# Projecting q and k of a pair of heads into one PSUM bank and copying both out in one instruction

## The chip, the core and the metric

The kernel runs on one core of a Trainium2 chip. Its engines work side by side and meet at semaphores: TensorE (PE in the rows, its weight loads PEld), VectorE (DVE), ScalarE (ACT), GpSimd (POOL), and SyncE (SP), which issues most DMAs. The metric is the device time of one execution in microseconds (us), as a median of several runs.

## What is computed

One block of a gated Flamingo layer: cross attention from x to a context, and a dense layer in fp8 arithmetic, each scaled by the tanh of a gate. Batch 32, 256 tokens, 512 features, 16 heads of 64.

```python
q = jnp.einsum('bte,hed->bhtd', index, Wq)      # index = layernorm(x)
k = jnp.einsum('bse,hed->bhsd', memory, Wk)     # memory = ctx
v = jnp.einsum('bse,hed->bhsd', memory, Wv)
scores = jnp.einsum('bhtd,bhsd->bhts', q, k) * HEAD ** (-0.5)
scores = jnp.where(causal, scores, neg_inf)
thresh = jax.lax.top_k(scores, k_top)[0][..., -1:]      # k_top = 25 of 256
scores = jnp.where(scores >= thresh, scores, neg_inf)
att = jax.nn.softmax(scores, axis=-1)
out = jnp.einsum('bhts,bhsd->bhtd', att, v)             # then @ W_proj + b_proj
x = x + jnp.tanh(g_xattn[0]) * attention
x = x + jnp.tanh(g_ffn[0]) * fp8_dense(layernorm(x))
```

## The kernel before

The work is cut into units: one unit is a pair of heads of one batch, 8 units (p = 0 to 7) per batch, 256 in all. Every engine has its own program, a hand-written pipeline over the units. While VectorE finds the thresholds of unit u (four rounds of eight maxima each over four tiles of scores, lines 793 and 798), TensorE projects q and k of unit u+1, multiplies the probabilities of unit u-3 by v, computes the scores of a unit ahead, transposes the probabilities of unit u-2 and projects the heads of unit u-4 out; ScalarE copies the results out of PSUM and computes penalties and exponentials of unit u-1; GpSimd subtracts the penalties and scales the probabilities. Work that comes once per batch is spread over the units: v in four pieces (at p = 0, 1, 3, 4), the transposes of the next batch's x (p = 2) and context (p = 5), and the dense layer of the batch before the last (p = 5 and 6).

The first two batches (0 and 1) and the last ones are written out; batches 2 to 29 run in a loop whose body holds two batches, an even one and an odd one. So the loop jumps back 13 times, always ahead of an even batch.

Projections, v, those transposes and the dense layer share two PSUM banks, ps_g[0] and ps_g[1], of 512 fp32 columns each. The list G_ORDER (line 63) gives the order of the uses in a batch; they take the two banks in turn. Before a use TensorE waits, in general() (line 344), until the use two before it has been copied out:

```python
pe.wait_ge(g_free, g_count(it, name) - 2)
```

ScalarE copies each use out in the same order and counts g_free up. q and k are two uses. In project_qk (line 358) q takes one bank and k the other, 12 matmuls of 256 columns each (line 354: four chunks of 128 features, each as high by high, low by high and high by low part). In empty_qk (line 579) ScalarE waits for q, copies its 256 columns to q_pair, waits for k and copies its 256 columns to k_pair. score (line 401) reads both of them one unit later. Since q and k are separate uses, the k projection of p = 2 follows the second piece of v (p = 1) by two places, so it takes the bank that this piece filled.

After a k copy ScalarE goes on, at p = 0 to 5, with copy_head (lines 634 and 635, it waits for the product with v, line 459); at p = 6 it first casts xt_hi (line 577), then copies the head, casts ct_hi and copies the scores (lines 592 and 594). GpSimd needs those casts for the low parts xt_lo and ct_lo (lines 936 and 940), which the projections at p = 7 wait for. The copy of the transposed probabilities to prob_t (lines 623 and 625) is what the product with v waits for.

Of the kernel before, what the change touches and what calls it, by code (L numbers as in the profile page):

```python
# [27 lines left out]
P = 128  # L28
BATCH, T, E = 32, 256, 512
# [4 lines left out]
TT = T // P  # L34
# [25 lines left out]

G_ORDER = [("q", 0), ("k", 0), ("v", 0, 0),
           ("q", 1), ("k", 1), ("v", 0, 1),
           ("q", 2), ("k", 2), ("tx", 0), ("tx", 1),
           ("q", 3), ("k", 3), ("v", 1, 0),
           ("q", 4), ("k", 4), ("v", 1, 1),
           ("q", 5), ("k", 5), ("tc", 0), ("tc", 1), ("ft",), ("q", 6), ("k", 6),
           ("fm", 0), ("fm", 1),
           ("q", 7), ("k", 7)]  # L70
G_PER_IT = len(G_ORDER)
G_BEFORE = 2 * TT + 2
PEELED = 2


# [18 lines left out]
def has_use(it, name):  # L94
    if name[0] in ("ft", "fm"):
        return has_batch(it, -2)
    if name[0] in ("tx", "tc"):
        return has_batch(it, 1)
    if name[0] in ("q", "k"):
        return has_unit(it, name[1] + 1)  # L100
    return has_batch(it, 0)


def g_before(it):

    if static(it):
        return G_BEFORE + sum(has_use(i, n) for i in range(it) for n in G_ORDER)
    return it * G_PER_IT + (g_before(PEELED) - PEELED * G_PER_IT)


def g_count(it, name):

    n = 1 + sum(has_use(it, x) for x in G_ORDER[:G_ORDER.index(name)])
    return g_before(it) + n
# [11 lines left out]
def program(nc, x, ctx, g_xattn, g_ffn, wq, wk, wv, w_proj, b_proj, kern, s_in, s_kern, bias, out):  # L126
    es = ExitStack()
    with es:
        def sb(name, shape, dt=F32):
            return es.enter_context(nc.sbuf_tensor(name, shape, dt))  # L130
# [16 lines left out]
        xt_hi, xt_lo = sb("xt_hi", [P, EC, T], F32R), sb("xt_lo", [P, EC, T], F32R)  # L147
        ct_hi, ct_lo = sb("ct_hi", [P, EC, T], F32R), sb("ct_lo", [P, EC, T], F32R)

        q_pair = sb("q_pair", [P, 2, T])  # L150
        k_pair = sb("k_pair", [P, 2, T])
        v_half = sb("v_half", [P, 2, TT, E])
        scores = sb("scores", [P, 2, S_LEN])
        rest = sb("rest", [P, S_LEN])
# [51 lines left out]
        g_full, g_free = sem("g_full"), sem("g_free")  # L206
# [134 lines left out]
        def _(pe):  # L341
            first_bank = [0]

            def general(it, name):

                pe.wait_ge(g_free, g_count(it, name) - 2)
                return ps_g[g_bank(it, first_bank[0], name)]

            def project(bank, w, xs_hi, xs_lo, pair):

                for c in range(EC):
                    cols = slice(pair * P, (pair + 1) * P)
                    for n, (a, b) in enumerate(((w_hi[w], xs_hi), (w_hi[w], xs_lo), (w_lo[w], xs_hi))):
                        last = nc.tensor.matmul(bank[:, 0:T], a[:, c, cols], b[:, c, :],  # L354
                                                start=(c == 0 and n == 0), stop=(c == EC - 1 and n == 2))
                return last

            def project_qk(it, p):

                nxt = (p + 1) % PAIRS  # L360
                bank = general(it, ("q", p))
                if static(it) and it == 0 and nxt % 2 == 0 and nxt > 0:
                    pe.wait_ge(w_split, W_CHUNKS.index(("k", nxt // 2)) + 1)
                if nxt == 0:
                    pe.wait_ge(x_split, it + 2)
                project(bank, "q", xt_hi, xt_lo, nxt).then_inc(g_full, 1)
                bank = general(it, ("k", p))
                if nxt == 0:
                    pe.wait_ge(c_split, it + 2)
                project(bank, "k", ct_hi, ct_lo, nxt).then_inc(g_full, 1)  # L370

            def project_v(it, half, chunk):

# [27 lines left out]
            def score(it, p):  # L401

                u = PAIRS * it + p
                if not has_unit(it, p + 1) or p == 0:
                    pe.wait_ge(g_free, g_before(it) if p == 0 else g_count(it, ("k", p - 1)))
                if has_unit(it, p - 1):
                    pe.wait_ge(scores_copied, 2 * u)
                pe.sem_inc(pe_passed, 1)
# [102 lines left out]
            pe.wait_ge(g_free, 2 * TT - 1)  # L511
            pe.wait_ge(x_split, 1)
            pe.wait_ge(w_split, 1)
            project(ps_g[0], "q", xt_hi, xt_lo, 0).then_inc(g_full, 1)
            pe.wait_ge(g_free, 2 * TT)
            pe.wait_ge(c_split, 1)
            pe.wait_ge(w_split, 2)
            project(ps_g[1], "k", ct_hi, ct_lo, 0).then_inc(g_full, 1)

            def body(it, parity):  # L520
                first_bank[0] = g_first(it, parity)
# [40 lines left out]
        def _(act):  # L562
            first_bank = [0]

            def copy_to(dst):
                def put(bank):
                    nc.scalar.copy(dst, bank).then_inc(g_free, 1)  # L567
                return put

            def empty(it, name, put, cols=slice(0, 512), dt=F32):  # L570

                act.wait_ge(g_full, g_count(it, name))
                put(ps_g[g_bank(it, first_bank[0], name)][:, cols].bitcast(dt))
# [5 lines left out]
            def empty_qk(it, p):  # L579
                u = PAIRS * it + p  # L580
                if has_unit(it, p - 1):
                    act.wait_ge(scores_done, 2 * u)
                empty(it, ("q", p), copy_to(q_pair[:, (p + 1) % 2, :]), slice(0, T))
                empty(it, ("k", p), copy_to(k_pair[:, (p + 1) % 2, :]), slice(0, T))

            def copy_scores(it, p):
                u = PAIRS * it + p
# [85 lines left out]
            nc.scalar.activation(gate_t[:], gates[:], ACT.Tanh).then_inc(gates_done, 1)  # L673
            act.wait_ge(consts_done, N_CONSTS)
            act.wait_ge(g_full, 2 * TT + 1)
            copy_to(q_pair[:, 0, :])(ps_g[0][:, 0:T])
            act.wait_ge(g_full, 2 * TT + 2)
            copy_to(k_pair[:, 0, :])(ps_g[1][:, 0:T])
            act.wait_ge(scales_done, 2)

            def empty_tokens(it, kind, t, dst):
# [434 lines left out]
```

## Time and profile before

| | us |
|---|---|
| median of 3 runs (lowest to highest) | 2468.09 (2465.7 to 2472.57) |
| the profiled execution, its own time | 2474.7 |
| span of the profiled execution, first to last instruction | 2472.2 |

| engine | busy us | share of the span |
|---|---|---|
| TensorE, matmuls | 2267.7 | 92% |
| VectorE | 2223.4 | 90% |
| GpSimd | 1777.6 | 72% |
| ScalarE | 1749.3 | 71% |

The durations used further down come from that one profiled execution. A busy share is a mean over stages with different limits; what one step is worth is read from the waits around it. In the groups by line, the time after the second bar is the idle time of the engine just before these instructions, and behind it what ended that idle time. In the rows in order of time, a bracket at the end gives the idle time before an instruction and what ended it; instructions overlap at their ends, so that the next one starts before the last one's time is over.

### The profile page before, as it was taken

To read this page: it belongs to the slowest core of one execution; us is meant where nothing else is said; L and a number is where in the kernel's file an instruction comes from. 1 tells how busy PE (TensorE), PEld (TensorE's weight loads), DVE (VectorE), ACT (ScalarE), POOL (GpSimd) and SP (SyncE) were. 2 spreads that over 40 slices of the span, in tenths; PEclk is the share of its full clock that TensorE was granted. 3 is DMA by queue.
4 is the path that set the end of the run, shared out by engine and by line. 5 is a ranking of instruction groups with operands and counts; after the bars stand their busy time and mean duration, and the time that the engine had idled before them with its cause. 6 is when DMAs were issued, how large, how long until landed. Compare 5 with 4: busy or idle time off the path is not lost.

```text
span 2472.2 us, 69132 instructions
## 1 busy us (share of the span) xinstructions
PE 2267.7 (92%) x19968; PEld 1935.4 (78%) x19968; DVE 2223.4 (90%) x11307; ACT 1749.3 (71%) x5558; POOL 1777.6 (72%) x2767
## 2 busy tenths in 40 slices
PE   6879999999999999999999999999999999999994
PEld 5768878788787888778788787887878888788882
DVE  6998999989899999999989898999989989899994
ACT  5756777776677776777767777776767767777773
POOL 4656777767677777777767677777777767677776
PEclk8989999999999999999999999999999999999997
DMA  4221222222222222222222222222222222222222
GB/s 144 99 99 52 95 89 95 70 95 85 90 81 93 78 95 79 95 79 95 78 87 86 96 78 89 85 88 86 95 79 87 86 87 86 88 87 86 79 72 75
DMA packets 80978, 215.72 MB, mean 87 GB/s; under 512 B 7088, under 2 KB 13872, under 8 KB 80560
## 3 DMA queue, kind: packets, MB, share of 16 engines
q10 hardware_dynamic: 35712, 130.04, 15.9%
q1 hardware_dynamic: 44848, 80.62, 9.7%
q8 instruction: 199, 3.26, 0.6%
q14 instruction: 219, 1.79, 0.2%
HBM read 189.66 MB, written 20.97 MB: 85 GB/s over the span
## 4 chain that ended last, share of the span: by engine, by line
PE 45%; DVE 28%; ACT 10%; issue 9%; POOL 7%; ACTq 1%; DMA 0%; DVEq 0%; POOLq 0%; another core or an unknown queue 0%; SPq 0%
PE ps_g L354 18%; DVE rest L798 12%; DVE top L793 12%; PE ps_g L380 10%; PE ps_y L480 5%; PE ps_x L459 4%; PE ps_s L415 3%; POOL prob L966 2%; PE ps_t L436 2%; POOL prob L921 1%; ACT prob L615 1%; ACT prob L604 1%; DVE bn L807 1%; DVE res L896 1%; POOL ct_lo L940 1%
## 5 line engine op out<-in xcount | busy, mean ns | idle before, releaser
L793 DVE MAX8 top<-rest 128x8 f32<-128x256 f32 (+3 forms) x3072 | 759.4, 309 | 0.0
L921 POOL TENSOR_SCALAR prob<-prob,row_inv 128x256 f32<-128x256 f32 (+3 forms) x1024 | 411.5, 421 | 480.1 <-DVE row_inv L776 475.3
L798 DVE MATCH_REPLACE8 rest<-top,rest 128x256 f32<-128x256 f32 (+3 forms) x2048 | 609.8, 308 | 0.0
L615 ACT ACTIVATE prob<-prob,max_bias 128x256 f32<-128x256 f32 (+3 forms) x1024 | 428.4, 428 | 216.7 <-POOL prob L966 216.5
L966 POOL TENSOR_TENSOR prob<-scores,prob 128x320 f32<-128x320 f32 x512 | 438.9, 878 | 80.3 <-ACT prob L604 80.2
L793 DVE MAX8 top<-scores 128x8 f32<-128x256 f32 (+3 forms) x1024 | 258.8, 312 | 155.5 <-ACT scores L592 152.7
L480 PE MATMUL ps_y<-w_out,head_hi 128*128 128x512 f32 x1024 | 382.3, 414 | 5.9 <-DVE res L875 3.9
L354 PE MATMUL ps_g<-xt_hi,wq_hi 128*128 128x256 f32 x1024 | 305.6, 298 | 83.4 <-ACT dense L689 34.3
L604 ACT ACTIVATE prob<-scores,thr_bias 128x256 f32<-128x256 f32 (+3 forms) x1024 | 357.1, 431 | 9.1 <-DVE thr_bias L802 9.1
L354 PE MATMUL ps_g<-ct_hi,wk_hi 128*128 128x256 f32 x1024 | 298.9, 292 | 53.1 <-ACT v_half L567 30.0
L798 DVE MATCH_REPLACE8 rest<-top,scores 128x256 f32<-128x256 f32 (+3 forms) x1024 | 304.7, 308 | 0.0
L354 PE MATMUL ps_g<-ct_lo,wk_hi 128*128 128x256 f32 x1024 | 295.1, 288 | 3.6 <-issue 3.6
L354 PE MATMUL ps_g<-xt_lo,wq_hi 128*128 128x256 f32 x1024 | 294.2, 287 | 0.0
L354 PE MATMUL ps_g<-xt_hi,wq_lo 128*128 128x256 f32 x1024 | 294.1, 287 | 0.0
L354 PE MATMUL ps_g<-ct_hi,wk_lo 128*128 128x256 f32 x1024 | 293.2, 286 | 0.0
L354 PEld LDWEIGHTS ps_g<-xt_hi,wq_hi 128*128 128x128 f32 x1024 | 199.6, 195 | 111.8 <-issue 42.1
L567 ACT COPY k_pair<-ps_g 128x256 f32<-128x256 f32 x256 | 95.3, 372 | 237.6 <-PE ps_g L354 234.6
L957 POOL TENSOR_TENSOR head_lo<-head_raw,head_hi 128x256 fp32r<-128x256 f32 x256 | 198.6, 776 | 73.2 <-ACT head_raw L635 70.7
L354 PEld LDWEIGHTS ps_g<-ct_hi,wk_hi 128*128 128x128 f32 x1024 | 200.8, 196 | 63.2 <-ACT v_half L567 34.5
L459 PE MATMUL ps_x<-prob_t,v_half 128*64 128x128 f32 x3072 | 226.2, 283 | 8.8 <-ACT prob_t L625 5.1
L480 PEld LDWEIGHTS ps_y<-w_out,head_hi 128*128 128x128 f32 x1024 | 194.5, 190 | 40.1 <-issue 6.7
L380 PE MATMUL ps_g<-wv_hi,ct_hi 128*128 128x512 f32 x512 | 214.8, 420 | 0.0
(107 smaller groups left out, 5809.8 us busy)
## 6 DMA issues: line engine op xcount, KB each, us to landing
w_out<-w_out_kept ACTq DMA_DIRECT2D x248, 512.0 KB, 3.3
x_in<-in_x SPq DMA_DIRECT2D x32, 512.0 KB, 4.1
x_in<-in_ctx SPq DMA_DIRECT2D x32, 512.0 KB, 4.2
res<-in_x SPq DMA_DIRECT2D x32, 512.0 KB, 3.3
out<-res SPq DMA_DIRECT2D x32, 512.0 KB, 2.9
w_out_kept<-w_out SPq DMA_DIRECT2D x8, 512.0 KB, 3.8
w_out_raw<-in_L_xattn_W_proj SPq DMA_DIRECT2D x8, 256.0 KB, 4.7
res<-in_L_xattn_Wq SPq DMA_DIRECT2D x3, 512.0 KB, 6.6
```

The lines of the kernel that those rows point to most:

```text
L354: last = nc.tensor.matmul(bank[:, 0:T], a[:, c, cols], b[:, c, :], start=(c == 0 and n == 0), stop=(c == EC - 1 and n == 2))
L380: last = nc.tensor.matmul(bank[:, :], a[:, c, keys], b[:, c, cols], start=(c == 0 and n == 0), stop=(c == EC - 1 and n == 2))
L459: last = nc.tensor.matmul(dst, v_half[:, pair // 4, chunk, cols], blocks[:, first:second + 1:second - first, :], start=(slot < 4), stop=(s ...
L480: last = nc.tensor.matmul(ps_y[t][:], head[:, b, tokens], w_out[:, b, part, :], start=(pair == 0 and n == 0), stop=(pair == PAIRS - 1 and ...
L567: nc.scalar.copy(dst, bank).then_inc(g_free, 1)
L604: nc.scalar.activation(prob[:, b, P_AT[j]:P_AT[j] + WIDTH[j]], scores[:, b, S_AT[j]:S_AT[j] + WIDTH[j]], ACT.Relu, bias=thr_bias[:, b, j:j ...
L615: nc.scalar.activation(at, at, ACT.Exp, bias=max_bias[:, b, j:j + 1], scale=SCALE, accum_out=row_sum[:, b, j:j + 1]).then_inc(exp_done, 1)
L793: found[j] = step(nc.vector.max(top[:, b, j, 8 * r:8 * r + 8], tile(scores, b, j) if r == 0 else tile(rest, None, j)))
L798: found[j] = step(nc.vector.match_replace(tile(rest, None, j), top[:, b, j, 8 * r:8 * r + 8], tile(scores, b, j) if r == 0 else tile(rest, ...
L921: return nc.gpsimd.tensor_scalar(out_, in_, a, b, ALU.mult, ALU.mult)
L957: nc.gpsimd.tensor_tensor(head_lo[:, b, :], head_raw[:], head_hi[:, b, :].bitcast(F32), ALU.subtract).then_inc(head_split, 1)
L966: nc.gpsimd.tensor_tensor(at, scores[:, b, lo:hi], at, ALU.subtract).then_inc(kept_done, 1)
```

## The change

q and k of a pair become one use of the bank ring, named "qk". Both are projected into one bank, q into columns 0 to 255 and k into columns 256 to 511, with one wait for the bank ahead of q and one count of g_full behind k. ScalarE waits once and copies all 512 columns in one instruction to a new tile qk_pair, of which q_pair and k_pair are now the two halves. G_ORDER has 19 entries in place of 27, and the first projections ahead of the loop change in the same way. All matmuls, their order and their operands stay.

```diff
-G_ORDER = [("q", 0), ("k", 0), ("v", 0, 0),
-           ("q", 1), ("k", 1), ("v", 0, 1),
-           ("q", 2), ("k", 2), ("tx", 0), ("tx", 1),
-           ("q", 3), ("k", 3), ("v", 1, 0),
-           ("q", 4), ("k", 4), ("v", 1, 1),
-           ("q", 5), ("k", 5), ("tc", 0), ("tc", 1), ("ft",), ("q", 6), ("k", 6),
+G_ORDER = [("qk", 0), ("v", 0, 0),
+           ("qk", 1), ("v", 0, 1),
+           ("qk", 2), ("tx", 0), ("tx", 1),
+           ("qk", 3), ("v", 1, 0),
+           ("qk", 4), ("v", 1, 1),
+           ("qk", 5), ("tc", 0), ("tc", 1), ("ft",), ("qk", 6),
            ("fm", 0), ("fm", 1),
-           ("q", 7), ("k", 7)]
+           ("qk", 7)]
...
-        q_pair = sb("q_pair", [P, 2, T])
-        k_pair = sb("k_pair", [P, 2, T])
+
+        qk_pair = sb("qk_pair", [P, 2, 2 * T])
+        q_pair, k_pair = qk_pair[:, :, 0:T], qk_pair[:, :, T:2 * T]
...
-                        last = nc.tensor.matmul(bank[:, 0:T], a[:, c, cols], b[:, c, :],
+                        last = nc.tensor.matmul(bank[:, at:at + T], a[:, c, cols], b[:, c, :],
...
-                bank = general(it, ("q", p))
+                bank = general(it, ("qk", p))
...
-                project(bank, "q", xt_hi, xt_lo, nxt).then_inc(g_full, 1)
-                bank = general(it, ("k", p))
+                project(bank, "q", xt_hi, xt_lo, nxt)
                 if nxt == 0:
                     pe.wait_ge(c_split, it + 2)
-                project(bank, "k", ct_hi, ct_lo, nxt).then_inc(g_full, 1)
+                project(bank, "k", ct_hi, ct_lo, nxt, T).then_inc(g_full, 1)
...
-                empty(it, ("q", p), copy_to(q_pair[:, (p + 1) % 2, :]), slice(0, T))
-                empty(it, ("k", p), copy_to(k_pair[:, (p + 1) % 2, :]), slice(0, T))
+                empty(it, ("qk", p), copy_to(qk_pair[:, (p + 1) % 2, :]))
...
-            copy_to(q_pair[:, 0, :])(ps_g[0][:, 0:T])
-            act.wait_ge(g_full, 2 * TT + 2)
-            copy_to(k_pair[:, 0, :])(ps_g[1][:, 0:T])
+            copy_to(qk_pair[:, 0, :])(ps_g[0][:])
```

How the instructions stand, TensorE in the odd batch of the loop at p = 2, the last q matmuls and the first k matmuls. ps_g0 and ps_g1 are the two banks; in brackets stands the semaphore that an instruction waits for. Before:

```order
L354 MATMUL ps_g1<-xt_hi,wq_hi 128x256
L354 MATMUL ps_g1<-xt_lo,wq_hi 128x256
L354 MATMUL ps_g1<-xt_hi,wq_lo 128x256
L346 REGISTER_ALU
L354 MATMUL ps_g0<-ct_hi,wk_hi 128x256 [waits g_free]
L354 MATMUL ps_g0<-ct_lo,wk_hi 128x256
```

and now:

```order
L355 MATMUL ps_g0<-xt_hi,wq_hi 128x256
L355 MATMUL ps_g0<-xt_lo,wq_hi 128x256
L355 MATMUL ps_g0<-xt_hi,wq_lo 128x256
L355 MATMUL ps_g0<-ct_hi,wk_hi 128x256
L355 MATMUL ps_g0<-ct_lo,wk_hi 128x256
```

The first k matmul has no wait for a bank any more, and the register step that made that wait's value is gone; k goes to q's bank.

ScalarE in the odd batch at p = 6, from the copies of q and k to the first copy of the scores. Before:

```order
L572 REGISTER_ALU [waits scores_done]
L567 COPY q_pair<-ps_g1 128x256 [waits g_full]
L572 REGISTER_ALU
L567 COPY k_pair<-ps_g0 128x256 [waits g_full]
L577 CAST xt_hi<-xt 128x1024
L634 CAST head_hi<-ps_x 128x256 [waits av_done,head_split,proj_done]
L635 COPY head_raw<-ps_x 128x256
L652 DMA w_out<-w_out_kept 128x1024 [waits proj_done]
L577 CAST ct_hi<-ct 128x1024
L591 REGISTER_ALU [waits kept_done]
L592 COPY scores<-ps_s0 128x320 [waits scores_done]
```

and now:

```order
L571 REGISTER_ALU [waits scores_done]
L566 COPY qk_pair<-ps_g0 128x512 [waits g_full]
L576 CAST xt_hi<-xt 128x1024
L632 CAST head_hi<-ps_x 128x256 [waits av_done,head_split,proj_done]
L633 COPY head_raw<-ps_x 128x256
L650 DMA w_out<-w_out_kept 128x1024 [waits proj_done]
L576 CAST ct_hi<-ct 128x1024
L589 REGISTER_ALU [waits kept_done]
L590 COPY scores<-ps_s0 128x320 [waits scores_done]
```

Two copies of 256 columns, each behind its own wait, have become one of 512 columns behind one wait; what follows stands as it did.

## Rows read from the trace of the kernel before

**Rows 1.** The page: busy us (share of the span) per engine, chain that ended last.

```profile
PE 2267.7 (92%) x19968; PEld 1935.4 (78%) x19968; DVE 2223.4 (90%) x11307; ACT 1749.3 (71%) x5558; POOL 1777.6 (72%) x2767
...
PE 45%; DVE 28%; ACT 10%; issue 9%; POOL 7%; ACTq 1%; DMA 0%; DVEq 0%; POOLq 0%; another core or an unknown queue 0%; SPq 0%
```

**Rows 2.** Groups by line: shapes xcount | busy us, mean ns | idle before, its releasers.

```profile
L354 PE MATMUL ps_g<-ct_hi,wk_hi 128*128 128x256 f32 x1024 | 298.9, 292 | 53.1 <-ACT v_half L567 30.0 <-POOL ct_lo L940 21.2 <-issue 1.9
...
L793 DVE MAX8 top<-scores 128x8 f32<-128x256 f32 (+3 forms) x1024 | 258.8, 312 | 155.5 <-ACT scores L592 152.7 <-DVE w_ffn L848 0.2
...
L567 ACT COPY k_pair<-ps_g 128x256 f32<-128x256 f32 x256 | 95.3, 372 | 237.6 <-PE ps_g L354 234.6
...
L567 ACT COPY v_half<-ps_g 128x512 f32<-128x512 f32 x128 | 72.1, 563 | 2.2 <-PE ps_g L380 2.2
...
L921 POOL TENSOR_SCALAR prob<-prob,row_inv 128x256 f32<-128x256 f32 (+3 forms) x1024 | 411.5, 421 | 480.1 <-DVE row_inv L776 475.3
...
L776 DVE RECIPROCAL row_inv<-row_sum 128x4 f32<-128x4 f32 x256 | 42.6, 167 | 3.5 <-ACT prob L615 3.5
```

**Rows 3.** Who waited for whom: us in total, times, longest us.

```profile
PE ps_g L354 <- ACT v_half L567: 30.0, 21, 4.7
```

**Rows 4.** TensorE in order of time (start us, us): k matmuls behind v_half's copy.

```profile
43.71 0.58 PE L354 MATMUL ps_g<-ct_hi,wk_hi 128*128 128x256 f32 x1 [4.72 <-ACT v_half L567]
...
289.94 0.39 PE L354 MATMUL ps_g<-ct_hi,wk_hi 128*128 128x256 f32 x1 [1.38 <-ACT v_half L567]
...
1332.64 0.39 PE L354 MATMUL ps_g<-ct_hi,wk_hi 128*128 128x256 f32 x1 [1.38 <-ACT v_half L567]
...
1334.06 0.28 PE L354 MATMUL ps_g<-ct_hi,wk_lo 128*128 128x256 f32 x1
1334.27 0.88 PE L459 MATMUL ps_x<-prob_t,v_half 128*64 128x128 f32 x12
...
2300.37 0.39 PE L354 MATMUL ps_g<-ct_hi,wk_hi 128*128 128x256 f32 x1 [1.25 <-ACT v_half L567]
```

**Rows 5.** VectorE in order of time, batch 17, start of p = 2.

```profile
1336.51 1.01 DVE L793 MAX8 top<-scores 128x8 f32<-128x256 f32 x4 [1.11 <-ACT scores L592]
```

**Rows 6.** ScalarE in order of time, batch 17, from p = 1 to p = 2.

```profile
1332.02 0.56 ACT L567 COPY v_half<-ps_g 128x512 f32<-128x512 f32 x1
1332.49 0.58 ACT L623 COPY prob_t<-ps_t 128x512 f32<-128x512 f32 x1
1332.97 0.37 ACT L625 COPY prob_t<-ps_x 128x256 f32<-128x256 f32 x1
1333.23 0.38 ACT L567 COPY q_pair<-ps_g 128x256 f32<-128x256 f32 x1
...
1335.27 0.37 ACT L634 CAST head_hi<-ps_x 128x256 fp32r<-128x256 f32 x1 [0.52 <-PE ps_x L459]
```

**Rows 7.** ScalarE in order of time, batch 15, p = 6.

```profile
1219.93 0.37 ACT L567 COPY k_pair<-ps_g 128x256 f32<-128x256 f32 x1
1220.20 1.05 ACT L577 CAST xt_hi<-xt 128x1024 fp32r<-128x1024 f32 x1
...
1222.62 0.45 ACT L592 COPY scores<-ps_s 128x320 f32<-128x320 f32 x1
```

**Rows 8.** VectorE in order of time, batch 15, start of p = 6.

```profile
1223.21 1.01 DVE L793 MAX8 top<-scores 128x8 f32<-128x256 f32 x4 [2.11 <-ACT scores L592]
```

**Rows 9.** GpSimd in order of time, batch 15, p = 6.

```profile
1224.12 1.71 POOL L966 TENSOR_TENSOR prob<-scores,prob 128x320 f32<-128x320 f32 x2 [1.24 <-ACT prob L604]
...
1228.10 2.39 POOL L940 TENSOR_TENSOR ct_lo<-ct,ct_hi 128x1024 fp32r<-128x1024 f32 x1
```

**Rows 10.** TensorE in order of time, batch 15, p = 7.

```profile
1230.64 0.36 PE L354 MATMUL ps_g<-ct_hi,wk_hi 128*128 128x256 f32 x1 [0.70 <-POOL ct_lo L940]
```

**Rows 11.** TensorE in order of time, first matmul after two of the loop's returns.

```profile
939.65 0.38 PE L354 MATMUL ps_g<-xt_hi,wq_hi 128*128 128x256 f32 x1 [1.81 <-issue]
...
1237.82 0.58 PE L354 MATMUL ps_g<-xt_hi,wq_hi 128*128 128x256 f32 x1 [3.47 <-issue]
```

More of the change, by code:

```diff
@@ L58 @@
 WIDTH = {j: ROWS * (j + 1) for j in TILES}
-G_ORDER = [("q", 0), ("k", 0), ("v", 0, 0),
-           ("q", 1), ("k", 1), ("v", 0, 1),
-           ("q", 2), ("k", 2), ("tx", 0), ("tx", 1),
-           ("q", 3), ("k", 3), ("v", 1, 0),
-           ("q", 4), ("k", 4), ("v", 1, 1),
-           ("q", 5), ("k", 5), ("tc", 0), ("tc", 1), ("ft",), ("q", 6), ("k", 6),
+G_ORDER = [("qk", 0), ("v", 0, 0),
[4 more added lines that the diff above has]
+           ("qk", 5), ("tc", 0), ("tc", 1), ("ft",), ("qk", 6),
            ("fm", 0), ("fm", 1),
-           ("q", 7), ("k", 7)]
+           ("qk", 7)]
 G_PER_IT = len(G_ORDER)
-G_BEFORE = 2 * TT + 2
+G_BEFORE = 2 * TT + 1
 PEELED = 2
@@ L98, in has_use @@
         return has_batch(it, 1)
-    if name[0] in ("q", "k"):
+    if name[0] == "qk":
         return has_unit(it, name[1] + 1)
@@ L347, in general, with project @@
                 return ps_g[g_bank(it, first_bank[0], name)]
-            def project(bank, w, xs_hi, xs_lo, pair):
+            def project(bank, w, xs_hi, xs_lo, pair, at=0):
                 for c in range(EC):
@@ L404, in score @@
                 if not has_unit(it, p + 1) or p == 0:
-                    pe.wait_ge(g_free, g_before(it) if p == 0 else g_count(it, ("k", p - 1)))
+                    pe.wait_ge(g_free, g_before(it) if p == 0 else g_count(it, ("qk", p - 1)))
                 if has_unit(it, p - 1):
@@ L513, in _ @@
             pe.wait_ge(w_split, 1)
-            project(ps_g[0], "q", xt_hi, xt_lo, 0).then_inc(g_full, 1)
-            pe.wait_ge(g_free, 2 * TT)
+            project(ps_g[0], "q", xt_hi, xt_lo, 0)
             pe.wait_ge(c_split, 1)
             pe.wait_ge(w_split, 2)
-            project(ps_g[1], "k", ct_hi, ct_lo, 0).then_inc(g_full, 1)
+            project(ps_g[0], "k", ct_hi, ct_lo, 0, T).then_inc(g_full, 1)
             def body(it, parity):
```

## Prediction

> **What bounds the kernel now.** I read the page's shares first, then the groups by line, then single waits in order of time. No engine is full: TensorE is busy 92% of the span and VectorE 90%, and the chain that ended last is 45% TensorE and 28% VectorE [rows 1]. So the two pass the lead to each other, and only waits that hold the leader count. Below, p is the pair of heads (0 to 7) in a batch; the loop body holds two batches, an even and an odd one.
>
> The groups by line show where the change can act [rows 2]. The first k matmul of a projection has 53.1 us of idle time before it, 30.0 us of that ended by the copy of v_half. Moving a 256-column half out of the bank takes 372 ns, a 512-column bank 563 ns. VectorE's first maximum of a unit waits 155.5 us in all, nearly always for the copied scores: those are the places where TensorE or ScalarE leads.
>
> In time, the 30.0 us fall at 21 places [rows 3], and fifteen of them are one pattern: at p=2 of every odd batch from batch 3 to 29, and of batch 30, TensorE sits idle 1.25 to 1.42 us before the first k matmul. The first, a middle one and the last stand in [rows 4]; the rest read the same. The cause is the rotation of the two banks: k needs the bank which v_half's second chunk filled, and ScalarE empties that late, after the exponentials. VectorE does wait at that moment: its scores are 1.11 us late [rows 5]. So this idle time is on the path. In the even batch TensorE itself is late after the loop's jump back, and the wait hardly shows.
>
> **Part 1: k no longer waits for v_half's copy.** In the changed kernel q and k are one use of the bank ring, so the k matmuls have no wait for a bank, and q's wait is for the pair before. The 1.38 us go, but not all of it is gained. Right behind k, TensorE multiplies by v, and that waits for prob_t, which ScalarE copies just after v_half. Now: v_half's copy starts at 1332.02 and takes 0.56, k starts at 1332.64, times-v at 1334.27 [rows 4, 6]. After: k has long ended (1332.64 less 1.38, plus the 1.63 from k's start to times-v, is 1332.89), prob_t's second part ends at 1332.97 + 0.37 = 1333.34, and times-v starts some 0.06 later, as k did after v_half's copy (1332.58 to 1332.64). That is 1333.40 in place of 1334.27: 0.87 us. The first matmul after an idle stretch takes 0.39 instead of 0.28 [rows 4], so I take 0.82. Does VectorE follow? Its wait there is 1.11 us, more than 0.82, so all of it arrives, and 0.3 us of wait is left. Behind it in p=3 to p=7 every engine hangs on this step or on VectorE, so all move up together. Fifteen times 0.82 is 12.3 us. The bounds: 0 (if GpSimd, which is still scaling the probabilities of the unit before, holds the next step) and 1.11 each, 16.7 us, VectorE's whole wait.
>
> The fifteen waits add up to 20.8 us, so the other six of the 21 make up 30.0 - 20.8 = 9.2 us. The largest, 4.72 us at 43.71 [rows 4], is in batch 0, where the weights are still being split by ScalarE and VectorE; I take 1 us from all six, bounds 0 and 9.2, nearer to 0 because more than half belongs to that start.
>
> **Part 2: one copy of 512 columns in place of two of 256.** In a row of copies the next starts 0.47 us after a 512-column one (1332.02 to 1332.49) and 0.26 to 0.27 after a 256-column one (1332.97 to 1333.23, 1219.93 to 1220.20) [rows 6, 7]. Two halves occupy ScalarE for 0.53, one bank for 0.47: 0.06 saved per unit, 256 times, 15 us. But ScalarE is busy 71% [rows 1] and sits idle 237.6 us before k's copy [rows 2]: q's copy was done while k was still being multiplied, so it cost nothing, and the saving is worth nothing. What counts is the time from the last k matmul to ScalarE's next step: 0.27 before, 0.47 after, 0.20 later.
>
> The trace shows q's copy at 1333.23, inside k's matmuls of 1332.64 to 1334.06 [rows 4, 6], so the two banks were used at once. The Trainium skill (PSUM — Partial Sum Buffer, "PSUM bank collisions raise a hardware error") says that two engines may not use one bank and the same partitions at a time, which speaks against a shared bank: the early copy of q is not merely left out, it would be forbidden. If the rule did not hold and q's half could leave early, the 6.2 us below would be 0 and the sum -13.3.
>
> Where does 0.20 show? At p=0 to 5 the next step is head_hi's cast, which waits 0.52 us for TensorE's times-v [rows 6]: covered, with 0.32 to spare. Without that cover every unit would pay, which is a rival below. At p=6 there is no cover: the copy is followed back to back by xt_hi (1219.93, 1220.20), two head copies, ct_hi and the scores at 1222.62, for which VectorE waits 2.11 us [rows 7, 8]; for the penalties at the end of the same string GpSimd waits 1.24 us, and its ct_lo, which follows without a pause [rows 9], ends the 0.70 us wait of k at p=7 [rows 10]. So the path to VectorE and the one to TensorE both get 0.20 later. At p=7 the copy delays the penalties by another 0.20; their users, the exponentials, are needed only by VectorE's last round, and VectorE's inverse waits for them 3.5 us in the whole span [rows 2]. So 0.20 once per batch, in the 31 batches that prepare a next one: 6.2 us lost. Bounds: 0 and 0.40 each, 12.4 us.
>
> **Part 3: nothing on other queues moves.** The DMAs, the GpSimd and VectorE programs keep their order. The other bank waits get no stricter: each use still waits for the use two before it, and the uses are now fewer, with q and k as one. q at p=3 still waits for the first xt copy, at p=7 for the first dense copy. ScalarE and TensorE lose some waits and register steps, which run beside matmuls.
>
> **Sum.** -12.3 - 1.0 + 6.2 = -7.1 us. The profiled execution took 2474.7 us (span 2472.2), which is 6.6 above the median of the runs and 2.1 above the slowest of them, so I put the difference on the median: 2468.1 - 7.1 = 2461.0 us. A measurement of this kernel can tell about 0.3% from no change, 7.4 us; the forecast lies just inside, at 0.29%.
>
> **Rivals.**
> *A, the loop's return decides.* Each of the thirteen returns to the loop's start leaves TensorE idle for a time that no engine ends: short ones like 1.81 us, long ones like 3.47 us [rows 11]; I count seven short and six long. The change takes waits and register steps out of the loop body, so the place at which the engine's next block of instructions is asked for shifts against the jump. All long would be 7 x 1.66 = +11.6, 2472.6 us; all short 6 x 1.66 = -10.0, 2451.0 us. For it: nothing in the work differs between a short and a long return. Against: the change is a few instructions in a body of thousands. The Trainium skill (Runtime: NRT & Kernel Launch, "Instruction fetch mechanics") says that a taken branch out of the fetched window waits for a fetch of the target's page; the idle time in [rows 11] agrees with such a stall, and by that rule these two ends are the ones to expect.
> *B, the gain of part 1 is lost again* because GpSimd (busy 72%, [rows 1]) is late at p=2 and the following steps: only part 2 remains, +6.2, 2474.3 us, inside 0.3%. For it: GpSimd starts its scaling only when VectorE has its inverse, which does not move. Against: this scaling waits 480.1 us for VectorE, 1.9 per unit [rows 2], so GpSimd has room to catch up within one unit.
> *C, slower: the late copy is paid in every unit.* If head_hi's 0.52 us of idle time [rows 6] is not there, for instance because the freed TensorE runs times-v earlier, every one of the 256 units pays 0.20: +51, less the 13.3 gained, 2506 us. It decides from the point at which times-v ends less than 0.47 us after the last k matmul where the cast now starts 0.37 + 0.52 = 0.89 after k's copy does [rows 2, 6]. Against: times-v itself takes 0.88 [rows 4] and can't start before k ends, so this would need a copy much dearer than v_half's.
> *D, the whole wait of VectorE goes* (1.11, part 1's upper bound) and p=6 hides its 0.20: -16.7 - 1.0, 2450.4 us.
>
> **How the numbers follow.** Forecast as summed, with its small terms a little off: 0.55. A long 0.10, A short 0.12, B 0.10, C 0.04, D 0.09. The forecast's own spread of some 5 us, from the returns and the unsure terms, puts about 0.35 of its 0.55 inside 0.3% and 0.20 beyond; A short and D are faster; A long and B lie inside, together with a fifth of their weight past the other side. Faster 0.40, within 0.3% 0.51, slower 0.09. The range that holds 8 in 10 goes from just above A's and D's lower ends to A's upper end: 2452 to 2472.
>
> **What would show each step.** Part 1: no k matmul waits for v_half any more; at p=2 of odd batches a new wait of about 0.7 us stands before times-v, ended by prob_t, and VectorE's wait there falls from 1.11 to some 0.3. Part 2: 256 copies of about 563 ns in place of 512 of 372; ScalarE's busy time falls by some 46 us (256 times 2 x 0.372 - 0.563); head_hi's wait shrinks from 0.52 to about 0.32; VectorE's wait at p=6 stays near 2.1 while the stretch from the last k matmul to its start grows by 0.2. Wrong would be: a head_hi without a wait (C), an odd p=2 with as late scores as before (B), or a total that follows the idle times at the thirteen returns rather than these waits (A).

## The result, and the profile after

| | us |
|---|---|
| before, median of 4 runs (lowest to highest) | 2470.33 (2465.7 to 2473.34) |
| after, median of 4 runs (lowest to highest) | 2450.41 (2449.3 to 2453.58) |
| ratio after to before, 95% interval | 0.9922 [0.9909, 0.9935] |
| profiled execution of after, its span | 2450.76, 2448.9 |

The changed kernel is faster by 0.8%, beyond the forecast of 2461.0 us and just below the range's low end of 2452. The groups of runs further down had the kernel before beside them, at medians of 2470.5 to 2474.6 us, but not the changed kernel; so a difference of some 3 us to its 2450.4 says little. The page of after, as in [rows 1], then its groups, which answer to [rows 2]:

```profile
PE 2250.7 (92%) x19937; PEld 1924.0 (79%) x19968; DVE 2224.9 (91%) x11307; ACT 1724.5 (70%) x5302; POOL 1773.5 (72%) x2767
...
L566 ACT COPY qk_pair<-ps_g 128x512 f32<-128x512 f32 x256 | 150.3, 587 | 350.8 <-PE ps_g L355 348.5
...
L789 DVE MAX8 top<-scores 128x8 f32<-128x256 f32 (+3 forms) x1024 | 258.8, 312 | 130.9 <-ACT scores L590 127.8
...
L355 PE MATMUL ps_g<-ct_hi,wk_hi 128*128 128x256 f32 x1024 | 295.5, 289 | 19.8 <-POOL ct_lo L936 19.8
...
L459 PE MATMUL ps_x<-prob_t,v_half 128*64 128x128 f32 x3072 | 225.3, 282 | 28.5 <-ACT prob_t L623 28.4
```

The idle time before the first k matmul is down from 53.1 to 19.8 us, all of it now for ct_lo; a wait for prob_t stands before the product with v; VectorE's wait for scores fell by 24.6 us. Batch 17 at p = 2 in order of time, TensorE, ScalarE and VectorE, against [rows 4 to 6]:

```profile
1319.39 0.28 PE L355 MATMUL ps_g<-ct_hi,wk_lo 128*128 128x256 f32 x1
1320.40 0.88 PE L459 MATMUL ps_x<-prob_t,v_half 128*64 128x128 f32 x12 [0.73 <-ACT prob_t L623]
```

```profile
1319.98 0.37 ACT L623 COPY prob_t<-ps_x 128x256 f32<-128x256 f32 x1
1320.24 0.59 ACT L566 COPY qk_pair<-ps_g 128x512 f32<-128x512 f32 x1
1321.40 0.37 ACT L632 CAST head_hi<-ps_x 128x256 fp32r<-128x256 f32 x1 [0.57 <-PE ps_x L459]
```

```profile
1322.64 1.01 DVE L789 MAX8 top<-scores 128x8 f32<-128x256 f32 x4 [0.23 <-ACT scores L590]
```

Part 1 reads as forecast: k runs through, times-v starts 0.05 us after prob_t's second part ends (1320.35), and VectorE waits 0.23 us in place of 1.11. Now p = 6 of batch 15 on ScalarE and VectorE, against [rows 7, 8]:

```profile
1208.49 0.59 ACT L566 COPY qk_pair<-ps_g 128x512 f32<-128x512 f32 x1 [0.33 <-PE ps_g L355]
1208.97 1.05 ACT L576 CAST xt_hi<-xt 128x1024 fp32r<-128x1024 f32 x1
```

```profile
1211.98 1.01 DVE L789 MAX8 top<-scores 128x8 f32<-128x256 f32 x4 [2.33 <-ACT scores L590]
```

The cast follows the copy by 0.48 us in place of 0.27, and VectorE waits 2.33 in place of 2.11: part 2's 0.2 us. The last difference is in the returns of the loop, [rows 11]. TensorE's waits ahead of the projections that no engine ends, before and then after (us in total, times, longest us):

```profile
PE ps_g L354 <- issue: 37.5, 22, 3.5
```

```profile
PE ps_g L355 <- issue: 28.3, 22, 2.2
```

Six of 13 returns were long before (2.87 to 3.48 us), seven short. After the change all 13 are short (1.58 to 2.19).

Where the 23.3 us between the two spans lie, from the starts of VectorE's first maxima in each unit, as means over batches 2 to 29:

| from unit to unit | before, us | after, us | times | change, us |
|---|---|---|---|---|
| odd batch, p = 1 to 2 | 8.66 | 7.78 | 14 | -12.3 |
| even batch, p = 1 to 2 | 9.00 | 8.45 | 14 | -7.7 |
| odd batch, p = 7 to the next batch | 12.67 | 12.12 | 14 | -7.7 |
| all batches, p = 5 to 6 | 9.69 | 9.90 | 28 | +5.9 |
| the rest (start, first and last two batches, end) | | | | -1.5 |

The first and fourth lines are the forecast's parts 1 and 2. The second and third, -15.4 us, it did not have: the third is the loop's return, the second comes one unit and a half behind it.

### The profile page after: what moved, and what is told of

It is laid out like the page before. It is cut to its first block, busy times and chain, and to the rows that moved or that the text cites. A ratio compares the mean times of both kernels' runs of the same rounds, so it can differ in the third digit from the quotient of the medians.

```text
span 2448.9 us, 68366 instructions
## 1 busy us (share of the span) xinstructions
PE 2250.7 (92%) x19937; PEld 1924.0 (79%) x19968; DVE 2224.9 (91%) x11307; ACT 1724.5 (70%) x5302; POOL 1773.5 (72%) x2767
## 3 DMA queue, kind: packets, MB, share of 16 engines
q8 instruction: 199, 3.26, 0.6%
## 4 chain that ended last, share of the span: by engine, by line
PE 47%; DVE 27%; ACT 10%; issue 8%; POOL 7%; ACTq 1%; DMA 0%; DVEq 0%; POOLq 0%; another core or an unknown queue 0%; SPq 0%
PE ps_g L355 19%; DVE rest L794 12%; DVE top L789 11%; PE ps_g L380 9%; PE ps_y L480 6%; PE ps_x L459 4%; PE ps_s L415 4%; PE ps_t L436 2%; POOL prob L962 2%; DVE bn L803 1%; POOL prob L917 1%; ACT prob L602 1%; ACT prob L613 1%; ACT prob_t L621 1%; PE ps_g L388 1%
## 5 line engine op out<-in xcount | busy, mean ns | idle before, releaser
L566 ACT COPY qk_pair<-ps_g 128x512 f32<-128x512 f32 x256 | 150.3, 587 | 350.8 <-PE ps_g L355 348.5
L355 PE MATMUL ps_g<-ct_hi,wk_hi 128*128 128x256 f32 x1024 | 295.5, 289 | 19.8 <-POOL ct_lo L936 19.8
L459 PEld LDWEIGHTS ps_x<-prob_t,v_half 128*64 128x64 f32 x3072 | 163.3, 137 | 75.2 <-ACT prob_t L623 47.0
```

The source lines that it names most:

```text
L355: last = nc.tensor.matmul(bank[:, at:at + T], a[:, c, cols], b[:, c, :], start=(c == 0 and n == 0), stop=(c == EC - 1 and n == 2))
L459: last = nc.tensor.matmul(dst, v_half[:, pair // 4, chunk, cols], blocks[:, first:second + 1:second - first, :], start=(slot < 4), stop=(s ...
```

## Experiments on the two parts

**The copy.** One more copy of 256 columns, ahead of the real one, at p = 6 alone; then at p = 0 to 5 alone.

```diff
+                if p == 6:          # second kernel: p < 6
+                    act.wait_ge(g_full, g_count(it, ("qk", p)))
+                    nc.scalar.copy(spare[:], ps_g[g_bank(it, first_bank[0], ("qk", p))][:, 0:T])
                 empty(it, ("qk", p), copy_to(qk_pair[:, (p + 1) % 2, :]))
```

> The changed kernel with one more copy of 256 columns of the pair's bank into a spare tile, ahead of the real one, at p=6 alone (once in each batch). Theory (at p=6 ScalarE's chain sets VectorE's start, so the 512-column copy costs its 0.2 us there): one copy of 256 columns more, 0.27 us to the next step, times 31 batches is +8.4 us, 2459 +-2 us, VectorE's wait ahead of p=6's following unit grows from 2.34 by 0.27 us. Rival (ScalarE has slack there, and p=6's 0.2 us in the two traces came from elsewhere): within 2 us of 2450.

> The changed kernel with one more copy of 256 columns of the pair's bank, ahead of the real one, at p=0 to p=5 of every batch (192 copies) and not at p=6. Theory (at p=0 to 5 ScalarE has 0.5 us to spare behind the pair's copy, as the prediction had it): within 4 us of 2450. Rival C (a later copy is paid in every unit): 192 x 0.27 = +52 us, 2502. Where scores are late at one of the six places, its share is 32 x 0.27 = 8.6 us.

At p = 6: 2460.53 us, +10.1 on the changed kernel. Its step from p = 5 to 6 is 10.18 in place of 9.90, which over 31 batches is 8.7; 0.9 is a later start. At p = 0 to 5: 2453.18, +2.8 with a start 1.1 later; 192 copies cost nothing that shows. So ScalarE sets the end at p = 6 and not at p = 0 to 5 (p = 7 was not tried): part 2 as forecast, rival C falls.

**k's wait, at every p.** The wait for the use just before is put back, the single copy stays. 250 instructions of waits already met (two waits to one instruction) ahead of TensorE's first work keep the code's place.

```diff
+            for _ in range(500):
+                pe.wait_ge(consts_done, 1)
             pe.wait_ge(consts_done, N_CONSTS)
...
+                pe.wait_ge(g_free, g_count(it, ("qk", p)) - 1)
                 project(bank, "k", ct_hi, ct_lo, nxt, T).then_inc(g_full, 1)
```

> The changed kernel, where k's matmuls wait again until the use of the general bank just before (v's half in odd and even batches at p=2) has been copied out: part 1 alone is undone, the single copy of 512 columns stays. The code is moved by 250 instructions so that the border ahead of the loop's branch stays where the changed kernel has it (56 instead of 58). Theory (the wait was worth 0.88 us in each of 15 odd batches, all of it kept): +13 us, 2463 +-3 us, VectorE's wait ahead of the first maxima of odd batches at p=2 goes from 0.2 back to 1.1 us, the returns stay short. Rival (the wait's end is given back at the next unit, as rival B had it): within 3 us of 2450.

2505.43 us. The 250 instructions delayed VectorE's first scores from 29.67 to 49.62 us, so 20.0 of the +55.0 are theirs. The other 35 are nearly three times the 13 expected: p = 2 of odd batches waits 1.11 us again, and 8 of 13 returns are long again. The wait does more than part 1.

**k's wait at p = 2 alone**, with not one instruction more or less on TensorE:

```diff
+                if p == 2:
+                    pe.wait_ge(g_free, g_count(it, ("qk", p)) - 1)
```

> The changed kernel, where k's matmuls wait for the copy of the general bank's use just before (v's half) at p=2 alone. TensorE has as many instructions as in the changed kernel, ahead of the loop and in it, so all of its code lies where it did. So far the kernels in which k waits again at every p had long returns (19 of 39 in three traces), those in which it doesn't had none (0 of 65 in five traces with the code's border near the branch). Theory 2 (TensorE's wait at p=2, some 55 us ahead of the branch, is what makes returns long, through the lateness of all that follows): part 1 undone (+13 us) and long returns, 5 to 8 of 13: 2470 to 2480 us. Rival (it is k's wait at p=7, the last one ahead of the branch, that does): part 1 undone alone, 2463 +-3 us, all returns short.

2469.90 us (0.9996 [0.9986, 1.0006] to the kernel before), and all 13 returns short, as the rival had it, but at a price of 19.5 in place of 13. VectorE in an odd and an even batch, 17 and 16:

```profile
1333.76 0.55 DVE L791 MAX8 top<-scores 128x8 f32<-128x256 f32 x2 [1.12 <-ACT scores L592]
...
1260.24 0.55 DVE L791 MAX8 top<-scores 128x8 f32<-128x256 f32 x2 [1.53 <-ACT scores L592]
```

and batch 16 in the changed kernel:

```profile
1250.02 0.55 DVE L789 MAX8 top<-scores 128x8 f32<-128x256 f32 x2 [1.06 <-ACT scores L590]
```

Odd batches lose 0.88 (8.66 against 7.78), and even ones 0.36 (8.81 against 8.45). With 0.87 in batch 30 that is 14 x 0.88 + 14 x 0.36 + 0.87 = 18.2; a start 1.1 later makes up the rest of the 19.2 between the two spans. The 0.36 rests on one profile of the changed kernel: e4, e5, e8 and e16 further down, also without the wait and with short returns, take 8.57 to 8.68 there. So the wait costs an even batch 0.13 to 0.36, and part 1 is worth 15 to 18 us. With the wait, an even batch's scores are never less than 1.09 us late; in the changed kernel they are 0.23 to 1.55 late, as the return leaves it. Part 1 pays in the even batches too, once a return is short.

## Experiments on the loop's return

TensorE's instructions arrive by a queue of their own, q8 on the page (199 packets, 3.26 MB: pieces of 16 KB). Near a branch the trace has one packet for the piece behind the loop's end, which is not needed, and one for the branch's target, as the count of instructions has it. The first theory was that the code's place against the borders of the pieces decides the returns. The numbers of instructions to a border, there and below, are estimates from the packets' times and a count of TensorE's instructions.

**The place of the code.** The kernel before, moved by 236 instructions; the changed one by 20; the changed one with a non-blocking wait and met waits in the loop, so that it stands as the one before; the changed one moved by 142.

```diff
+            for _ in range(472):    # 40 in e2_after_moved
+                pe.wait_ge(consts_done, 1)
             pe.wait_ge(consts_done, N_CONSTS)
```

```diff
# e8_after_place_of_before
+                pe.wait_ge(g_free, g_count(it, ("qk", p)) - 2)
                 project(bank, "k", ct_hi, ct_lo, nxt, T).then_inc(g_full, 1)
...
+                    if p < 7 and has_batch(it, -2) and has_batch(it, 2) and not static(it):
+                        for _ in range(2):
+                            pe.wait_ge(consts_done, 1)
                     if p < 7 and has_unit(it, p - 2):
                         turn_prob(it, p, 2)
```

> The kernel before, with 472 waits that are already met (two to an instruction) put ahead of TensorE's first work, where it stands idle until 8.6 us: every later TensorE instruction lies 236 places further on, and nothing else changes. By the traces TensorE's instructions come in pieces of 16 KB; the last border of a piece lies about 78 instructions ahead of the loop's branch in the kernel before, and about 58 ahead of it in the changed kernel. This kernel has the 58 of the changed one. Theory 1 (the place of the code decides whether a return is long): all 13 returns are short (TensorE idle under 2.3 us), the 6 or 7 long ones of about 3.2 us are gone, and the time falls from 2470 to 2455..2460 us although q and k are copied apart as before. Rival (the returns became short because the changed kernel waits less or copies less): 2470 +-3 us, the long returns stay. Odd batches still wait 1.1 us at p=2 by both.

> The changed kernel with 40 such waits (20 instructions) ahead of TensorE's first work: the last border of a piece of code lies about 78 instructions ahead of the loop's branch again, as in the kernel before. Theory 1: about half of the 13 returns are long again, 2450 becomes 2460..2465 us, with p=2 and p=6 of every batch as in the changed kernel. Rival: 2450 +-3 us, all returns short.

> The changed kernel whose code stands as in the kernel before: k's wait is back but for a count that has been passed long before (it never blocks), 14 more instructions with waits that are already met stand in the loop (one ahead of the transposes of probabilities in each of p=0 to 6) and 2 ahead of it, so that the last border of a piece lies 78 instructions ahead of the loop's branch and the first 44 behind its target (78 and 46 in the kernel before). Theory 1 (the place of the code alone decides the returns): some 6 of 13 returns are long as before, 2450 becomes 2460 to 2466 us. Rival (the returns are short because k no longer waits for v's copy, wherever the code lies): all 13 short, 2450 to 2454.

> The changed kernel moved on by 142 instructions (waits that are already met, where TensorE stands idle in the first two batches), so that the last border lies about 200 instructions ahead of the loop's branch, far ahead of the load of w_out, and the first about 160 behind its target. By 20 instructions the move in e2_after_moved gave a second stall of 0.9 to 1.9 us behind every return, where only 28 instructions stand between the target and the first border. Theory (a return pays for the pieces it needs at once: the target's, then the next one if the first is soon used up): first stall as now, 1.6 to 2.2 us, no second one (now 0.3 to 0.7 in 9 of 13), 2445 to 2450. Rival (the stalls depend on something else than the distance to the borders): long returns or second stalls somewhere, 2455 to 2480.

The first: 2489.98 us, of which 16.5 are a later start (first scores at 47.40 in place of 30.90); without them 2473.5, as the kernel before in the same runs (2473.57), with 5 long returns. The third: 2454.13, +3.7, of which 2.6 are a later start, and no long return. So the theory falls twice: the place of the changed kernel doesn't shorten the returns of the one before, and the place of the one before doesn't lengthen those of the changed one.

The second, 2481.78 us, is 31.4 slower than the changed kernel without one long return. Its price is another: behind every return stands a second stall of 0.87 to 1.91 us. The step from p = 7 to the next batch is 1.46 longer than in the changed kernel and that from p = 1 to 2 of even batches 0.66, together 29.7 us. One return of it:

```profile
489.54 0.38 PE L355 MATMUL ps_g<-xt_hi,wq_hi 128*128 128x256 f32 x1 [1.54 <-issue]
...
492.48 0.39 PE L355 MATMUL ps_g<-xt_lo,wq_hi 128*128 128x256 f32 x1 [1.50 <-issue]
```

About 28 instructions lie between its branch target and the next border; they are used up before the next piece arrives: its packet runs from 490.1 to 491.3 us, and TensorE is idle from 491.0 to 492.5. The fourth has some 160 there: 2443.77, -6.6 on the changed kernel although it starts 2.6 later, and no second stall. The place of the code is worth tens of us, but it isn't what the change altered.

**The wait at p = 7.** It is the last projection ahead of the branch. k's first matmul there also waits for ct_lo, which does hold TensorE (0.70 us in [rows 10]). Three kernels add one wait to the changed one, each of them met long before; the fourth is the kernel before with the bank's wait taken earlier.

```diff
                 if nxt == 0:
                     pe.wait_ge(c_split, it + 2)
+                if p == 7:          # e11_k_waits_at_7
+                    pe.wait_ge(g_free, g_count(it, ("qk", p)) - 1)
+                if p == 7:          # e16_met_wait_at_7
+                    pe.wait_ge(g_free, g_count(it, ("qk", p)) - 3)
+                if p == 7:          # e18_other_wait_at_7
+                    pe.wait_ge(scores_copied, 2 * (PAIRS * it + p) - 5)
```

```diff
# e19_before_bank_first
+                if nxt == 0:
+                    k_bank = general(it, ("k", p))
                 project(bank, "q", xt_hi, xt_lo, nxt).then_inc(g_full, 1)
-                bank = general(it, ("k", p))
+                bank = k_bank if nxt == 0 else general(it, ("k", p))
```

> The changed kernel, where k's matmuls wait for the use just before (the second feed-forward matmul's copy) at p=7 alone, the last projection ahead of the loop's branch; that copy is done by then, so the wait itself costs nothing. The loop has 2 instructions more, the code ahead of it 2. Theory 2 (p=2's wait makes returns long): all 13 short, 2450 +-3 us. Rival (p=7's wait makes them long): 5 to 8 of 13 long, 2458 to 2466 us, with p=2 as in the changed kernel.

> The changed kernel with a wait of k's matmuls at p=7 for a count of copied banks that was reached two uses earlier, so it never holds. The program puts it on an instruction of its own ahead of k's first matmul, and the wait for ct_lo, which does hold TensorE 0.7 us there, stays on the matmul as in the changed kernel. Ahead of the loop and in it there are as many instructions as in e11_k_waits_at_7 (+2 and +2). Theory 3 (a return is long where the wait for ct_lo stands on an instruction of its own, a register's sum or a bare wait, ahead of the matmul, so that TensorE's sequencer stops there and comes later to what lies behind the branch): all 13 returns short, 2450 +-3 us. Rival (4 instructions more, or one more wait at that place, make them long): 4 to 8 long, 2458 to 2470 us.

> The changed kernel with another wait of k's matmuls at p=7: for the scores' copies of three units earlier, met long before. Its count needs a register of its own; the program puts the wait for ct_lo on the instruction that works the register out and this wait on the matmul, instruction for instruction as in e11_k_waits_at_7, with no wait for a bank in it. Theory 3: long returns as in e11_k_waits_at_7, 4 to 8 of 13, 2458 to 2470 us. Rival (the copy of the bank just before is what k waits for near the branch): all short, 2450 +-3 us.

> The kernel before, q and k copied apart as ever, but at p=7 the wait for k's bank is taken ahead of q's matmuls, not between q's and k's. The copy it waits for is done some 4 us ahead of the branch, when TensorE starts q, so nothing starts later; but the wait for ct_lo, which in the kernel before stands on an instruction of its own, then is the only one of k's first matmul and stands on the matmul. Theory 3: all 13 returns short, the odd batches' wait at p=2 and the copies as before, -11 to -15 us, 2457 to 2461. Rival (the single copy or the missing wait at p=2 has a part in the short returns): long returns as before, 2470 +-3 us.

How the first k matmul of p = 7 stands in the odd batch, in e18_other_wait_at_7 and then in the changed kernel (semaphores waited for in brackets; c_split counts ct_lo):

```
L371 REGISTER_ALU [waits c_split]
L355 MATMUL ps_g<-ct_hi,wk_hi 128x256 [waits scores_copied]
```

```
L355 MATMUL ps_g<-ct_hi,wk_hi 128x256 [waits c_split]
```

In these programs a matmul keeps one wait, and a second one goes to an instruction ahead of it. In the kernel before, the bank's wait stayed on the matmul, and the one for ct_lo got an instruction of its own: the trace has its record (line 369) 1.96 us ahead of the branch at 635.8 us.

| kernel | wait for ct_lo at p = 7 | long returns | median, us |
|---|---|---|---|
| before | ahead of the matmul | 6 of 13 | 2470.3 |
| e1_before_moved | ahead | 5 of 13 | 2490.0 |
| e3_k_waits_again | ahead | 8 of 13 | 2505.4 |
| e11_k_waits_at_7 | ahead | 6 of 13 | 2465.9 |
| e18_other_wait_at_7 | ahead | 8 of 13 | 2470.1 |
| after | on the matmul | 0 of 13 | 2450.4 |
| e16_met_wait_at_7 | on the matmul | 0 of 13 | 2453.2 |
| e19_before_bank_first | on the matmul | 0 of 13 | 2465.9 |

Counting the other kernels here, a wait on the matmul gave 0 long returns of 155 (none over 2.24 us idle), one ahead of it 33 of 65 (2.85 to 3.54). e11 and e18 have the same instructions and differ only in what the added wait is for; both have long returns, so the bank plays no part. e16 has the same number of instructions, and none. e19 shows it in the kernel before: 2465.87 us, 0.9965 [0.9951, 0.9979], with copies and p = 2 as they were (the kernel before stood at 2474.59 in these runs, not at the table's 2470.3). Its gain of 8.7 is smaller than the 11 to 15 expected; from the first scores of batch 2 to those of batch 30 it is 12.1, and the profile loses 2.8 again ahead of that and 1.6 behind it, for reasons that no run here tells.

What a long return is, shows in q8's packets (number, MB, share) in the 6 us ahead of a branch and the 2 us behind it. In e18_other_wait_at_7, branch at 927.8 us, the view of the stretch ahead has no line of q8. The stretch behind, and the first matmul after it:

```profile
q8 instruction: 2, 0.03, 10.5%
```

```profile
932.66 0.57 PE L355 MATMUL ps_g<-xt_hi,wq_hi 128*128 128x256 f32 x1 [2.99 <-issue]
```

In e16_met_wait_at_7, branch at 928.0, ahead, behind and the first matmul:

```profile
q8 instruction: 1, 0.02, 1.3%
```

```profile
q8 instruction: 1, 0.02, 4.0%
```

```profile
931.90 0.38 PE L355 MATMUL ps_g<-xt_hi,wq_hi 128*128 128x256 f32 x1 [1.99 <-issue]
```

In the long return the unneeded piece's packet starts behind the branch, together with the target's; in the short one it starts ahead of it. So it is at all 33 long returns, and no other has two packets behind the branch. (In e9, e13, e14 and e15 no piece comes in the 6 us ahead either; without their 38 returns it is 0 of 117 on the matmul.) That the wait's place delays this piece by stopping the engine's sequencer is argued, not shown: the Trainium skill (Perfetto Trace Analysis, "Per-engine timelines") says that an instruction which only the sequencer executes holds it through its semaphore wait, while an engine instruction's wait stands in a queue and the sequencer reads on. The counts agree with that, 33 of 65 against 0 of 155. Why only half of such returns are long, no run here tells.

**What follows a return.** Its price does not end with the idle time. Behind 6 of the 13 returns of the kernel before, the granted clock of TensorE stands at half, 1.2 in place of 2.4 GHz, for 27.3 us in all; in the changed kernel behind 3, for 10.2 us, and in e2_after_moved behind 9, for 54.6. A stretch behind a long return before, then one behind a short return after (start and end, length, busy us and number of instructions of TensorE, its weight loads, VectorE, ScalarE and GpSimd, then the granted clock, DMA share and GB/s):

```profile
640.00:646.80 6.80, 5.69 (x28) 5.47 (x29) 4.84 (x15) 0.79 (x3) 2.65 (x5) 0.50 0.23 86
```

```profile
635.90:642.70 6.80, 6.54 (x63) 5.52 (x62) 5.13 (x18) 3.75 (x11) 4.51 (x8) 1.00 0.35 117
```

In all kernels here it fell behind 24 of 33 long returns and 40 of 187 short ones, never more than 3.3 us behind the end of TensorE's idle time. Behind short returns the even batch's scores at p = 2 were 1.41 to 1.67 us late where it fell. Where it did not, they were 1.09 to 1.20 late with the bank wait at p = 2 and 0.22 to 1.61 without it. So the even batches' 7.7 us of the table are not the bank wait's alone; no run parts the clock from the idle time.

**Faster versions.** Moving ct_hi's copy behind the scores' copies; that with the move by 142; four batches to the loop's body; that with ct_hi later.

```diff
-                    if p == 6 and has_batch(it, 1):
-                        high_part(ct_hi, ct, c_high)
                     if has_unit(it, p):
                         copy_scores(it, p)
+                    if p == 6 and has_batch(it, 1):
+                        high_part(ct_hi, ct, c_high)
```

```diff
-            with eng.Fori(PEELED // 2, (BATCH - 2) // 2) as pair:
-                for parity in range(2):
-                    body(2 * pair + parity, parity)
+            with eng.Fori(0, (BATCH - 4) // 4) as four:
+                for n in range(4):
+                    body(4 * four + (PEELED + n), n % 2)
```

> The changed kernel with ScalarE's copy into ct_hi (once in each batch, at p=6) moved behind the copies of that unit's scores. It lies ahead of them on ScalarE and VectorE waits 2.34 us for the scores there. Theory (ScalarE's chain ahead of the scores sets VectorE's start at p=6): the copy leaves the chain, 0.7 to 1.0 us in each of 31 batches, -20 to -30 us, 2420 to 2430, unless ct_lo, which POOL makes of it, comes so much later that k's projection at p=7 is what VectorE waits for next: then part of it is lost and the gain is nearer to 0..10 us. Rival (the scores at p=6 wait for TensorE, not for ScalarE): 2450 +-3.

> The changed kernel with both edits that made it faster alone: the copy into ct_hi behind that unit's scores (-11.4 us alone), and the code moved on by 142 instructions (-6.6 us alone, 2.6 us of which its later first scores took). Theory (the two act in different places, p=6 and the loop's return): they add up, 2430 to 2435 us. Rival (both work through the same wait): 2438 to 2444 us.

> The changed kernel with four batches in the body of the loop in place of two, for every engine: 6 returns of the loop in place of 13. Theory (each return of TensorE costs about 2 us of VectorE's time, 1.4 us in the odd batch's last period and 0.4 to 0.6 behind it): 7 returns fewer, -10 to -15 us, 2435 to 2440. Rival (the stall at a return is hidden behind VectorE's work, or the longer loop brings fetch stalls of its own on any engine): 2447 or more.

> The changed kernel with four batches in the loop's body (-14.9 us alone) and the copy into ct_hi behind that unit's scores (-11.4 us alone). Theory (they act in different places): they add up, 2424 +-4 us. Rival (they share one wait): 2430 or more.

ct_hi later: 2438.99 us, -11.4; p = 5 to 6 falls from 9.90 to 8.96, but p = 6 to 7 rises from 7.66 to 8.16, half of it given back one unit on. No wait does that: VectorE's thr_bias at p = 6 takes 0.89 us in place of 0.41, beside GpSimd's ct_lo, which ends with it; in the changed kernel ct_lo ends ahead of it. That the one holds up the other is not shown by an experiment. With the move: 2433.43. Four batches: 2435.50, -14.9, 2.1 per return saved. Both: 2424.15, 0.9807 [0.9777, 0.9837], the fastest of all; the gains add up.

## Why the prediction was wrong

- *What bounds it* held: the time followed the waits of the leading engine, and busy shares hardly moved.
- *Part 1's mechanism* held: 0.88 per odd batch against 0.82. Its size did not: e10's steps price it at 15 to 18 us (19.5 between the medians) against 13.3. The first step that failed is "in the even batch TensorE itself is late after the loop's jump back, and the wait hardly shows". Hidden behind a long return, the bank wait was the next thing late once the returns were short.
- *Part 2* held: 0.21 in place of 0.20, once per batch, +5.9 in the table's 28 batches against +6.2 in 31. Over all units head_hi's wait gave the cover: its total fell from 102.3 to 65.6 us, 0.19 for each of 193 times. At batch 17, p = 2, it did not shrink (0.57), since there times-v now waits for prob_t. ScalarE's busy time fell by 24.8 us, not 46; nothing hung on it.
- *Part 3* is where the sum failed: waits that "run beside matmuls" were entered at nothing. One of them, k's bank wait at p = 7, held nobody, but pushed the wait for ct_lo off the matmul. Put back alone (e11) it costs 15.5 us; taken out of the kernel before alone (e19) it gains 8.7. From the first scores of batch 2 to those of batch 30 the profiles agree, 12.6 us more and 12.1 less. So the term entered at nothing was worth some 12 us, by the loop's returns and what follows them.
- *Rival A* came true in its "all short" half, at a chance of 0.12. That its 2451.0 us is so near is luck: the returns gave 12 us in place of its 10.0, and it had no part for the even batches. Its reason, a shift of the code, fell with e1 and e8. That "nothing in the work differs between a short and a long return" was right, and should have led to the question what stands ahead of the branch.
- *Rival B* fell: the odd batches' 0.88 arrives in every one. *C* fell with e5. *D* named the same time, 2450.4, by luck: 0.23 of VectorE's wait is left and p = 6 pays.

Together, from the first scores of batch 2 to those of batch 30: -12.1 (the returns, e19) + 5.9 (part 2) - 17.0 (the bank wait at p = 2, e10 against the changed kernel) = -23.2. The two profiles differ by 21.5 us there; the forecast for the whole was -7.1.

## What to carry to other kernels

A wait that never holds its engine is not free if it shares an instruction with one that does: see which of them stays on the instruction and which gets one of its own, above all just ahead of a loop's branch. When two waits of one engine lie in a row, price the second as if the first were gone before calling it hidden. With a loop of some thousand instructions on an engine that leads, count the returns and price them singly; a longer body saved 2.1 us for each return less here.

## What had not been expected of the hardware

- Twenty instructions of met waits ahead of the first work made the kernel 31.4 us slower (e2), 142 made it 6.6 faster (e9). The second stall came to stand behind all 13 returns with the one, and behind none with the other (9 in the changed kernel). The Trainium skill (Runtime: NRT & Kernel Launch, "Instruction fetch mechanics") has pieces of 16 KB fetched in sequence and a branch that waits for its target's; q8's packets agree, and the second stall is the next piece of that sequence.
- Instructions that only wait for what is long met are not cheap in a row: 236 of them put off TensorE's first matmul from 8.67 to 26.79 us, though it was idle until 8.67 anyway.
